# Attention products of a decoder layer on one core: two column tiles of 64 against four of 32

### Which function is being tuned?

```python
scores = jnp.einsum('bhqd,bhkd->bhqk', q, k) / math.sqrt(D_HEAD)
scores = jnp.where(causal, neg_inf, scores)
vals, idx = jax.lax.top_k(scores, K_S)
masked = jnp.put_along_axis(jnp.full_like(scores, -jnp.inf), idx, vals, axis=-1, inplace=False)
attn = jax.nn.softmax(masked, axis=-1)
out = jnp.einsum('bhqk,bhkd->bhqd', attn, v)
...
h = jax.nn.relu(jnp.einsum('edi,bsi->bsed', proj_in, x))
o = jnp.einsum('eid,bsed->bsei', proj_out, h)
return jnp.einsum('bsei,bse->bsi', o, gate)
```

### What was edited?

For each head there were two matmuls, one for each half of the queries (64 columns of the array, four query blocks). Now there are four, one for each 32 columns (two query blocks). The same numbers are multiplied; the output rows, the buffers, the schedule's tables and all waits stay. The matmuls of the launch's attention products go from 512 to 1024 (records from 1024 to 2048), and the stationary operand of each from 128x64 to 128x32. `STRIPS` is the list of the four 32-row slices and `SH` is 4, both already in the kernel.

```diff
                     for h in range(HG):
-                        for half in range(2):
-                            rows = slice(HALF * QB * half, HALF * QB * (half + 1))
+                        for s, rows in enumerate(STRIPS):
                             last = pe.matmul(ps_misc[rows, h * VW:(h + 1) * VW],
-                                             pt_sb[:, k % 2, h ^ SH * half, HALF * half:HALF * (half + 1), :]
+                                             pt_sb[:, k % 2, h ^ SH * (s // 2), 2 * s:2 * s + 2, :]
                                              .rearrange("p j q -> p (j q)"),
                                              v_sb[:, v % RING, b * HEADS + g * HG + h, :], start=True, stop=True)
                     last.then_inc(pv_ready, 1)
```

### What did one profiled run look like?

How to read it: one execution, slowest core, us unless ns; L and a number is a source line. 1 busy time by engine, 2 the same in 40 slices (tenths; PEclk the granted TensorE clock), 3 DMA queues, 4 the chain that set the end, 5 groups by cost and what they waited for, 6 DMA issues and landing times. The chain is left out here.

```text
span 608.4 us, 20338 instructions
## 1 busy us (share of the span) xinstructions
PE 540.9 (89%) x7156; PEld 464.0 (76%) x7156; DVE 470.6 (77%) x2995; ACT 386.2 (63%) x909; POOL 344.8 (57%) x336
## 2 busy tenths in 40 slices
PE   4578559999999999998999999999999999989942
PEld 3466437888788878887888878887888888878831
DVE  1777987958988998698889898989899999623213
ACT  2777766866667667575677657776686767455520
POOL 3458662874556556465375646655655556656831
PEclk9698859999999999999999999999999999999985
DMA  8253341010010010000100100010001000000000
GB/s 226 78 189 113 116 146 37 4 36 19 3 36 3 3 55 19 3 3 2 54 19 3 55 2 20 3 54 1 20 3 38 2 3 2 19 0 3 19 0 17
DMA packets 21925, 21.72 MB, mean 36 GB/s; under 512 B 1856, under 2 KB 19776, under 8 KB 21824
## 3 DMA queue, kind: packets, MB, share of 16 engines
q1 hardware_dynamic: 21824, 20.42, 11.1%
HBM read 18.32 MB, written 2.10 MB: 34 GB/s over the span
## 5 line engine op out<-in xcount | busy, mean ns | idle before, releaser
L478 POOL TENSOR_TENSOR h_lo<-h_raw,h_hi 128x512 f16<-128x512 f32 x128 | 148.9, 1165 | 128.8 <-ACT h_raw L598 128.0
L793 PE MATMUL ps_o<-w_hi,h_lo 128*128 128x256 f16 x512 | 139.8, 273 | 2.7 <-POOL h_lo L478 2.5
L777 PE MATMUL ps_z<-x1t_hi,w_lo 128*128 128x256 f16 x512 | 139.8, 273 | 0.5 <-DVE x1t_lo L935 0.5
L777 PE MATMUL ps_z<-x1t_hi,w_hi 128*128 128x256 f16 x512 | 139.6, 273 | 0.0
L777 PE MATMUL ps_z<-x1t_lo,w_hi 128*128 128x256 f16 x512 | 139.6, 273 | 0.0
L793 PE MATMUL ps_o<-w_hi,h_hi 128*128 128x256 f16 x512 | 139.6, 273 | 0.0
L793 PE MATMUL ps_o<-w_lo,h_hi 128*128 128x256 f16 x512 | 139.5, 273 | 0.0
L879 DVE MATCH_REPLACE8 taken<-next,taken 128x48 f32<-128x48 f32 (+2 forms) x576 | 127.5, 233 | 0.1
L594 ACT ACTIVATE h_hi<-ps_z 128x512 f16<-128x512 f32 x128 | 76.1, 594 | 72.0 <-PE ps_z L777 71.9
L499 POOL TENSOR_TENSOR acc<-go_sb,acc 128x512 f32<-128x512 f32 x56 | 71.4, 1276 | 60.9 <-ACT go_sb L608 60.5
L874 DVE MAX8 next<-taken 128x8 f32<-128x48 f32 (+2 forms) x576 | 95.8, 234 | 0.0
(11 more groups left out here) (110 smaller groups left out, 978.0 us busy)
## 6 DMA issues: line engine op xcount, KB each, us to landing
w_raw<-in_w1t SPq DMA_DIRECT2D x8, 512.0 KB, 4.1
w_raw<-in_w2t SPq DMA_DIRECT2D x8, 512.0 KB, 5.8
xt_sb<-in_xt SPq DMA_DIRECT2D x8, 256.0 KB, 3.1
x_sb<-in_x SPq DMA_DIRECT2D x8, 256.0 KB, 2.7
out<-out_sb SPq DMA_DIRECT2D x8, 256.0 KB, 2.3
xa_sb<-in_xt SPq DMA_DIRECT2D x7, 256.0 KB, 3.0
ctx_sb<-in_ctx_w SPq DMA_DIRECT2D x8, 128.0 KB, 3.0
itok_sb<-in_itok SPq DMA_DIRECT2D x8, 128.0 KB, 2.8
```

The source lines that it names most:

```text
L478: nc.gpsimd.tensor_tensor(h_lo[:, e % 2, 2 * z:2 * z + 2, :], h_raw[:, z, :, :], h_hi[:, e % 2, 2 * z:2 * z + 2, :], ALU.subtract)\
L777: last = pe.matmul(ps_z[z][:, d * UT:(d + 1) * UT], w[:, e, c, at:at + P], x[:, c, :], start=n == 0, stop=n == len(terms) - 1)
L793: last = pe.matmul(ps_o[e % 2][:, b * D:(b + 1) * D], h[:, e % 2, c, b * SEQ:(b + 1) * SEQ], w[:, e, c, :], start=n == 0, stop=n == len(te ...
```

### What were the times without the change?

| | before |
|---|---|
| median of 3 runs | 613.27 us (613.09 to 615.28) |
| profiled execution, time | 610.15 us |
| profiled execution, span | 608.4 us |
| TensorE matmuls, busy | 540.9 us (89%) |
| TensorE weight loads, busy | 464.0 us (76%) |
| VectorE, busy | 470.6 us (77%) |
| ScalarE, busy | 386.2 us (63%) |
| GpSimd, busy | 344.8 us (57%) |
| the attention products (matmuls) | 36.7 us, 1024 records |

### What did the forecast say?

TensorE was taken to bound the kernel where the change acts: 28 attends, each 0.37 us shorter, save 10.4 us, and about 1.5 us come back as new waits, so 613.3 - 8.9 = 604.4 us, range 598.5 to 612.5.

### Faster or slower?

Faster: a run takes 1.2% less time than it did.

| | before | after |
|---|---|---|
| median of 6 runs | 613.18 us (609.58 to 615.53) | 605.75 us (601.06 to 607.12) |
| profiled execution, time | 610.15 us | 605.08 us |
| profiled execution, span | 608.4 us | 603.3 us |
| TensorE matmuls, busy | 540.9 us | 527.5 us |
| the attention products (matmuls) | 36.7 us, 1024 records | 23.8 us, 2048 records |

The ratio is 0.9884, 95% interval 0.9853 to 0.9916: 1.2% faster, about 7 us, and at least 5. The attention products themselves are 12.9 us shorter. So close to half of what the change took from TensorE did not reach the end (by the medians; in the two profiled executions, 5.1 us apart, 60% of it), and that part is the question of this study.

The account below looks back on a forecast made before the run.

Parts of the forecast that it names:

- TensorE bounds the kernel there: Between 300 and 450 us, TensorE's matmuls are busy for 146.4 of 150 us and bound the kernel.
- Halving the columns shortens an attend by 0.30 to 0.50 us, 0.37 taken: Each attend on TensorE, 1.11 us before: 0.30 us shorter at the scores' load pace, 0.50 if loads scale with columns.
- The loads of four tiles over the same 128 rows may take turns, 641 us: Rival: at 32 ns per load, an attend takes 1.0 us more, the kernel 641 us; chance of over 0.5% slower 0.11.
- 28 of the 32 attends count: Four attends of the first stretch run while TensorE has room; the other 28 lie on its full list, saving 10.4 us.
- About 1.5 us come back as new waits: Other engines' lists are in fixed order and VectorE is 89% busy, so about 1.5 us of the saving is lost.

### Why was the prediction right?

**The main cause.** The kernel is 7 us faster, ratio 0.9884 (0.9853 to 0.9916), because each of the 32 attends (the step with the attention products of one tile of eight heads) takes 0.74 instead of 1.11 us on TensorE, which was busy for 97% of the middle of the kernel. One column tile takes a stationary operand of 64 columns every 58 ns and one of 32 every 35, and four column tiles of the array load side by side where two did. Only about half of the 0.375 us per attend reaches the end, because two of the four attends of each unit (two sequences; eight units in the launch) are followed by a wait for another engine that takes the saving up.

**"TensorE bounds the kernel there": right.** Its matmuls were busy for 146.4 of 150 us before and 145.4 after.

**"Halving the columns shortens an attend by 0.30 to 0.50 us, 0.37 taken": right.** It measured 0.375 us; that it fell between the bounds was earned, that it hit the estimate so closely was luck. The bounds came from the loads of the scores (11 ns a record in four tiles at once) and from loads that scale with their columns; 64 loads took 0.64 us, between the 0.71 and 0.51 that they gave. Two runs show the two halves of the reason. With the same matmuls in an order that stays in one column tile for eight heads, an attend took 1.90 us instead of 0.74: side by side is worth 1.16 us. With matmuls of 48 columns added to the kernel before, each cost its tile 45 ns, between 58 ns for 64 columns (loads of 1.01 us, less 0.14 for the last, in 15 rounds) and 32 ns for 32 columns in one tile alone (nine loads in 0.37 us), or 35 ns with four tiles at work. The three, 32, 45 and 58 ns, are 13 ns apart for every 16 columns. The Trainium skill, TensorE: Matmul & The Clock Gate, section LDWEIGHTS (loading the stationary operand), states a load time of the columns divided by 1.2 in ns, whatever the contraction, which is 27, 40 and 53 ns. The steps between the sizes agree with this trace; each of the measured values lies 5 ns above, and the 35 ns with four tiles at work 8.

**"The loads of four tiles over the same 128 rows may take turns, 641 us": ruled out.** The records of the new form came every 8.4 ns, while one tile by itself takes one every 32 ns. The Trainium skill, same page, Part 3: Packing small matmuls, gives a speed-up of 2.38 times for three column tiles at 512 moving columns; with the 17 moving columns here, four tiles side by side took 0.74 us where one after the other took 1.90, 2.6 times.

**"28 of the 32 attends count": a little too many.** The first eight, up to 164 us, brought 0.24 us in the profiled executions. That figure is clouded by two things that are not shown to come from the change: the changed kernel's execution stood 0.84 us behind before its first attend, and between 94.5 and 97.5 us TensorE's granted clock was at its lower level in it and at the upper in the kernel before. Apart from these, TensorE's waits for ScalarE's weight conversion grew by 5.3 us in the first 96 us, but an idle of 3.4 us inside one attend went away, so 1.9 us are new. The prediction left out only the four attends that ran while TensorE had room.

**"About 1.5 us come back as new waits": this is the term that was mis-sized.** Between 163.9 and 537.5 us, 24 attends saved 9.0 us and the list of TensorE moved by 4.86: 4.1 us came back there. They come back at two places in each unit. Behind the first attend TensorE waits for GpSimd's `h_lo`, which was 0.2 us and became 0.6; behind the third for VectorE's `p_sb`, which was 0.3 us and became 0.7. With the narrow tiles in the second and fourth attend alone, both waits stayed as they were before and the stretch gained 4.29 us; with the narrow tiles in the first and third alone, the waits were 0.6 and 0.7 us and it gained 0.49. And with one VectorE step moved so that `p_sb` comes sooner, the third attend kept its whole 0.37 to 0.38 us in each of the five units that were moved. The kernel before already showed both waits at 0.2 to 0.3 us each; such a wait, however short, says that the engine on the other side arrives last, so that a saving in front of it is worth nothing as long as the awaited work does not itself start behind the saving. I had looked at VectorE's busy share (134.0 of 150 us) in place of the waits that stand behind each attend.

**The sum.** Forecast 613.3 - 8.9 = 604.4 us, measured 605.75. The attend was sized well; the forecast gain of 8.9 us was 1.5 us more than the 7.4 between the medians, since the losses were taken too small. That it came so close is in part luck: the profiled executions, on which the account above rests, lie 5.1 us apart, and the losses they show are far more than 1.5 us.

**What stays open.** In the profiled executions the difference is 5.1 us, of the medians 7.4; 5.1 is just the least that the interval allows. How much of the rest lies in the start-up was not settled. There the granted clock of TensorE changes between its two levels, 2.4 and 1.2 GHz (its mean from 25 to 90 us was 0.76 before and 0.79 after), not at the same moments in every execution, and the traces stand from 1.25 us behind to 0.76 ahead of the kernel before at 164 us for the kernels with two narrow attends a unit. What the wait for `p_sb` costs the whole launch was not measured either: moving one VectorE step took that wait away, but the kernel took 627.1 us, because a larger wait, for the normalised attention output, came elsewhere. The wait for `h_lo` was never taken away; its part rests on the traces and on narrowing pairs of attends.

### What carries over to other kernels?

These float32 products with few moving columns (17) were paid by the columns of the stationary operand. With such products, try more column tiles with a narrower stationary operand for each, and go round them: the same 64 records took 0.74 us going round and 1.90 us tile by tile.

To price a saving on the busiest engine whose list is fixed, walk from each instance to the next wait of that engine. If a wait stands there already, even one of 0.2 us, and what it waits for does not start behind the saving, count the saving as lost; if none does, count it whole. Here the first kind brought 0.49 us in twelve attends and the second 4.29. The other direction is not symmetric: in two other kernels (the four tiles one after the other; 48-column matmuls added), attends 0.7 to 0.8 us longer than before cost some 86% of that, since only the 0.4 us of idle time per unit was absorbed.

### What did the hardware show that was not expected?

- Loads of 32 columns come every 32 ns in one column tile that works alone, and every 35 ns in each of four that work at once, so the four together give a record every 8.4 ns. One tile takes 48 columns every 45 ns and 64 every 58 ns: 5 ns and 0.83 ns for each column fit the three.
- VectorE's product on two operands in SBUF (int32 and float32 in, bfloat16 out, 128x128) takes 0.28 us, and 1.35 us when it meets a 128x512 GpSimd addition: the addition ran from 201.10 to 202.45 us, the product from 201.24 to 202.59. A move of one VectorE step by half a slot of the schedule brought more of them together: the products of five units took 32.8 us in place of 18.4, and the kernel 627.1 us where the changed kernel took 605.8. The Trainium skill, Advanced Engine Details and Errata, GPSIMD Details, says that GpSimd shares a read and a write interface with VectorE and that VectorE instructions with two inputs in SBUF conflict; this trace agrees.
- After the idle of 3.8 us that this made on TensorE, its granted clock fell to the lower of its two levels and came back a few us later. The columns are the stretch, its length, busy us of TensorE's matmuls, its loads, VectorE, ScalarE and GpSimd, the granted clock, the DMA share and GB/s:

```profile
210.00:213.00 3.00, 2.25 (x21) 1.77 (x19) 2.83 (x22) 1.08 (x2) 1.67 (x3) 1.00 0.00 0
213.00:216.00 3.00, 0.00 (x0) 0.00 (x0) 2.96 (x23) 0.00 (x0) 0.29 (x1) 0.81 0.01 3
216.00:219.00 3.00, 2.92 (x14) 2.32 (x15) 3.00 (x24) 1.57 (x4) 0.14 (x1) 0.50 0.49 157
...
222.00:225.00 3.00, 3.00 (x28) 2.58 (x27) 2.29 (x11) 1.03 (x4) 0.40 (x3) 1.00 0.03 8
```
